# Attention and expert kernel on one core: VectorE's side steps pause around GpSimd's split, and three score maxima move to each half's head

**Profile.** The page is one execution under the profiler, slowest core; times in us unless marked ns, Lnnn a source line. Parts: engine busy times, 40 slices in busy tenths (PEclk is TensorE's granted clock), DMA queues, the critical chain, the costliest instruction groups (busy, mean ns, idle before and its releaser), DMA issues.

```text
span 1558.0 us, 31827 instructions
## 1 busy us (share of the span) xinstructions
PE 1251.6 (80%) x9085; PEld 725.6 (47%) x9196; DVE 1147.4 (74%) x3374; ACT 886.1 (57%) x2005; POOL 520.4 (33%) x481
## 2 busy tenths in 40 slices
PE   2398897888888798997867777677878788889996
PEld 1244454454444398886212323132323232269996
DVE  5666876877867477885867888788887877647675
ACT  0055554555555466785265756566656556647674
POOL 3201223223121246754222242423333221034654
PEclk9899998999999899998789999898989999999999
DMA  3232112022120223232212121221302020032443
GB/s 115 97 126 84 40 62 99 22 78 83 37 79 16 88 71 92 72 93 70 61 64 79 30 76 46 64 61 30 93 24 85 24 85 16 1 122 75 119 113 84
DMA packets 99137, 108.16 MB, mean 69 GB/s; under 512 B 15946, under 2 KB 84821, under 8 KB 98779
## 3 DMA queue, kind: packets, MB, share of 16 engines
q1 hardware_dynamic: 89748, 88.97, 18.5%
q0 software_dynamic: 9216, 17.07, 3.4%
HBM read 58.32 MB, written 49.12 MB: 69 GB/s over the span
## 4 chain that ended last, share of the span: by engine, by line
PE 48%; DVE 22%; issue 11%; ACT 8%; DMA 5%; SPq 4%; POOL 1%; DVEq 0%; ACTq 0%; another core or an unknown queue 0%; POOLq 0%
PE ps L1645 8%; PE ps L1836 7%; DVE negmax L1322 7%; PE ps L1856 7%; PE ps L1629 7%; PE ps L1611 6%; ACT shared L805 3%; PE ps L1732 2%; DMA stacks<-maxparts 2%; PE ps L1671 2%; PE ps L1614 2%; SPq L543 1%; DVE xn L998 1%; PE ps L1632 1%; DVE rk L1252 1%
## 5 line engine op out<-in xcount | busy, mean ns | idle before, releaser
L805 ACT ACTIVATE shared<-ps 128x512 f32<-128x512 f32 (+3 forms) x1024 | 500.8, 519 | 428.3 <-PE ps L1632 213.7
L1322 DVE TENSOR_REDUCE negmax<-ps 128x1 f32<-128x512 f32 (+3 forms) x864 | 549.7, 662 | 206.1 <-PE ps L1614 113.4
L1629 PE MATMUL ps<-stacks 128*128 128x512 bf16 (+3 forms) x969 | 334.7, 356 | 85.2 <-ACT shared L805 56.3
L1611 PE MATMUL ps<-stacks 128*128 128x512 bf16 (+3 forms) x968 | 324.8, 362 | 89.5 <-DVE negmax L1322 62.6
L1645 PE MATMUL ps<-shared,vones 128*16 128x512 f32 (+3 forms) x2048 | 239.7, 541 | 5.0 <-ACT oT L813 1.1
L1611 PEld LDWEIGHTS ps<-stacks 128*128 128x128 bf16 x1024 | 103.0, 101 | 294.0 <-DVE negmax L1322 204.5
L1629 PEld LDWEIGHTS ps<-stacks 128*128 128x128 bf16 x1024 | 101.3, 100 | 250.2 <-ACT shared L805 184.2
L761 POOL DMA_INDIRECT expert_rows<-shared,row_ids x160 | 160.4, 1003 | 166.0 <-DVE shared L1529 104.4
L710 POOL DMA_INDIRECT expert_lists<-rec_out,slots x128 | 124.5, 973 | 210.7 <-DVE rec_out L1288 175.9
L1856 PE MATMUL ps<-w,stacks 128*128 (+1 forms) x1280 | 175.6, 279 | 9.2 <-DVE stacks L1515 6.6
L1856 PEld LDWEIGHTS ps<-w,stacks 128*128 128x128 f32 x1280 | 158.6, 194 | 13.1 <-issue 12.2
(11 more groups left out here) (231 smaller groups left out, 1833.0 us busy)
## 6 DMA issues: line engine op xcount, KB each, us to landing
part_blocks<-parts SPq DMA_DIRECT2D x96, 144.0 KB
stacks<-part_blocks SPq DMA_DIRECT2D x64, 216.0 KB
part_blocks<-parts SPq DMA_DIRECT2D x96, 128.0 KB
stacks<-part_blocks SPq DMA_DIRECT2D x64, 192.0 KB
shared<-expert_lists SPq DMA_DIRECT2D x160, 66.0 KB, 2.0
shared<-in_wstream SPq DMA_DIRECT2D x16, 322.0 KB, 4.6
ystage<-expert_rows SPq DMA_DIRECT2D x16, 256.0 KB
stacks<-expert_rows SPq DMA_DIRECT2D x16, 256.0 KB
```

What stands on the lines that cost most here:

```text
L805: nc.scalar.activation(probs[:, quad % 4, h, 0:w], ps[:, SBANKS + i % EBANKS, 0:w], ACT.Exp, scale=SCALE).then_inc(s["exp_done"], 1)
L1322: nc.vector.tensor_reduce(negmax[:, half, :].rearrange("p (g t q) -> p g t q", g=2, q=NT)[:, g, h0:h0 + nh, q], ps[:, i % SBANKS, 0:nh * w ...
L1611: mm = nc.tensor.matmul(ps[:, i % SBANKS, o:o + w], qstacks[odd][:, first_tile(g) + h, q * P:(q + 1) * P], kstacks[odd][:, first_head(g) + ...
L1629: mm = nc.tensor.matmul(st[:, 0:S - q0], kstacks[odd][:, first_head(g) + h, kt * P:(kt + 1) * P], qstacks[odd][:, first_tile(g) + h, q0:S] ...
```

**Starting point.**

| | before |
|---|---|
| device time, median of 3 runs | 1560.13 us (1558.07 to 1564.25) |
| the profiled execution | 1559.87 us, span 1558.0 us |
| TensorE busy / weight loads | 1251.6 us (80%) / 725.6 us (47%) |
| VectorE busy | 1147.4 us (74%) |
| ScalarE busy | 886.1 us (57%) |
| GpSimd busy | 520.4 us (33%) |
| chain that ended last, by engine | PE 48%, DVE 22%, issue 11%, ACT 8%, DMA 5% |

**Task.**

```python
x = x + attn_a(layernorm(x))      # Q, K = rope(x @ Wq.T), rope(x @ Wk.T)
                                  # softmax(causal(Q @ K.T / sqrt(8))) @ V @ Wo.T
x = x + ffn(layernorm(x))         # top 2 of softmax(x @ router.T), gates renormalised,
                                  # relu(x @ w1[e].T + b1[e]) @ w2[e].T + b2[e]
h = log_map0(layernorm(x))        # attn_b: x * arcsinh(|x| sqrt(c)) / (|x| sqrt(c))
q, k = exp_map0(h @ Wq.T + bq), exp_map0(h @ Wk.T + bk)     # sinh(n)/n per head
q_t, k_t = sqrt(1/c + sum(q*q)), sqrt(1/c + sum(k*k))
x = x + softmax((q_t * k_t.T - q @ k.T) / sqrt(8)) @ v @ Wo.T + bo
x = x + ffn(layernorm(x))
```

**Change tried.** Five edits. In attention b VectorE does all side steps that it can at place 1.68 of a batch and then none until 0.08 of the next; only maxima, and side steps that must be reached, run there (in attention a the two places are 2.0 and -1.0, so nothing pauses). In attention b GpSimd's `split` waits until the list places of batch b-1 are known (`entries_ready`), with many places of `PLACE["b"]` moved. The first three score units of each half (`SBANKS` is 3) get the place 0.0. The remainder of the maxima (`maxrest`) is kept in PSUM, and the bank is released after all four steps of the cut and not after two. The loads of the stacks of attention b's batch 0, in the expert stage before it, are issued at tiles 72 and 75 and not both at 72; the last batch's two list writes go from tiles 27 and 31 to 29 and 32.

```diff
@@ -50,7 +50,7 @@
 LAYERS = 2
 EPS = 1e-5
 MASKED = -1e30
-DVE_STEPS = {"a": (0, 42, 2, 8), "b": (8, 43, 2, 22)}
+DVE_STEPS = {"a": (0, 42, 3, 8), "b": (8, 43, 3, 22)}
 PIECES = {"a": (1, 1, 1, 1), "b": (2, 1, 1, 1)}
 POOL_STEPS = 10
 FFN_STEPS = 35
@@ -92,11 +92,12 @@
           "vproj": 0.24, "normT": 0.38, "proj0": 0.60, "proj1": 0.88, "proj2": 1.12, "proj3": 1.28, "rstd": 1.50,
           "vcopy1": 0.16, "vcopy0": 1.16},
     "b": {"oT0": 0.20, "oT1": 0.31, "oT2": 0.42, "oT3": 0.53, "onormT": 0.66, "oproj": 0.78, "rstd2": 1.02,
-          "norm2T": 1.17, "rec": 1.19, "logits": 1.30, "rexp": 1.56, "rank": 1.70,
-          "vproj": 0.23, "normT": 0.33, "proj0": 0.42, "proj1": 0.52,
-          "square": 0.60, "root": 0.74, "sinh": 0.92, "hypT0": 1.12, "hypT1": 1.24, "hypT2": 1.36, "hypT3": 1.48,
-          "rows": 0.98, "rstd": 1.20, "nc": 1.40, "ln": 1.56,
+          "norm2T": 1.16, "rec": 1.18, "logits": 1.28, "rexp": 1.50, "rank": 1.60,
+          "vproj": 0.23, "normT": 0.33, "proj0": 0.44, "proj1": 0.55,
+          "square": 0.64, "root": 0.78, "sinh": 0.96, "hypT0": 1.20, "hypT1": 1.36, "hypT2": 1.50, "hypT3": 1.64,
+          "rows": 0.90, "rstd": 1.10, "nc": 1.28, "ln": 1.42,
           "vcopy1": 0.16, "vcopy0": 1.16}}
+QUIET = {"a": (2.0, -1.0), "b": (1.68, 0.08)}
 END_PLACE = {"oT0": 0.20, "oT1": 0.31, "oT2": 0.42, "oT3": 0.53, "onormT": 0.66, "oproj": 0.78, "rstd2": 0.96, "norm2T": 1.06,
              "rec": 1.08, "logits": 1.16, "rexp": 1.34, "rank": 1.44, "vcopy1": 0.16}
 ACT_FIRST = ("rec", "rexp", "ln", "square", "root", "sinh", "vcopy0", "vcopy1")
@@ -104,7 +105,7 @@
 
 
 EARLY = {
-    "sp": {("rows", 0): 25, ("rows", 1): 34, ("rows", 2): 46, ("write0", 0): 68, ("write1", 0): 70, ("stack", 0): 72},
+    "sp": {("rows", 0): 25, ("rows", 1): 34, ("rows", 2): 46, ("write0", 0): 68, ("write1", 0): 70, ("stack0", 0): 72, ("stack1", 0): 75},
     "pool": {("rows", 0): 22, ("rstd", 0): 25, ("nc", 0): 28, ("rows", 1): 34, ("rstd", 1): 37, ("nc", 1): 40,
              ("sinh0", 0): 42, ("sinh1", 0): 44, ("rows", 2): 47, ("rstd", 2): 51, ("nc", 2): 54, ("sinh0", 1): 66,
              ("sinh1", 1): 68},
@@ -120,7 +121,7 @@
            ("hypT3", 0): 57, ("vproj", 0): 59, ("normT", 1): 61, ("proj0", 1): 63, ("proj1", 1): 65, ("hypT0", 1): 77,
            ("hypT1", 1): 79, ("hypT2", 1): 80, ("hypT3", 1): 80}}
 LATE = {
-    "pool": {"rstd2": 9, "scatter0": 27, "scatter1": 31},
+    "pool": {"rstd2": 9, "scatter0": 29, "scatter1": 32},
     "dve": {"oT0": 1, "oT1": 2, "oT2": 3, "oT3": 4, "oproj": 8, "rstd2": 12, "logits": 15, "rexp": 20, "rank": 22,
             "count": 26, "numbered": 30, "coded": 34},
     "act": {"onormT": 7, "norm2T": 14, "rec": 14, "rexp": 19},
@@ -136,19 +137,29 @@
     return list(end * (at[:-1] + at[1:]) / (2 * at[-1]))
 
 
-def order(ph, eng, e, s, at, end=SCORES_END):
+def timed(ph, eng, e, s, at, end=SCORES_END):
 
 
     exps = [S + P - (kt * P if ph == "a" else 0) for _ in range(2) for kt in range(NT) for _ in range(4)]
     maxima = [n * ((q + 1) * P if ph == "a" else S) + P for _, q, _, n in UNITS[ph]] + [S + P]
     items = [(p, ("e", i)) for i, p in enumerate(spread(exps, 1.0) if e else [])]
-    items += [(p, ("s", i)) for i, p in enumerate(spread(maxima, end) if s else [])]
+    items += [(p if i >= SBANKS else 0.0, ("s", i)) for i, p in enumerate(spread(maxima, end) if s else [])]
     for p, name in at:
         if eng == "dve":
             items.append((p, ("ahead", name)))
         lag = 0.0 if eng == "act" and name in ACT_FIRST else LAG[eng]
         items.append((min(p + lag, 1.0), ("side", name)))
-    return [item for _, item in sorted(items, key=lambda it: it[0])]
+    return sorted(items, key=lambda it: it[0])
+
+
+def order(*args):
+
+    return [item for _, item in timed(*args)]
+
+
+def places_of(*args):
+
+    return [p for p, _ in timed(*args)]
 
 
 def batch_order(ph, eng, half, prev, following):
@@ -157,7 +168,12 @@
     names += (PREP[ph] + PREP_END[ph] if following >= 2 else []) + (NORM[ph] if following >= 3 else [])
     place = PLACE[ph] if following else END_PLACE
     at = [(place[name] - half, name) for name in names if half <= place[name] < half + 1]
-    return order(ph, eng, True, following >= 1 or not half, at)
+    items = order(ph, eng, True, following >= 1 or not half, at)
+    if eng == "dve":
+        place = QUIET[ph][0] - 1 if half else QUIET[ph][1]
+        n = sum(p < place for p in places_of(ph, eng, True, following >= 1 or not half, at))
+        items.insert(n, ("quiet" if half else "resume", None))
+    return items
 
 
 def prologue_order(ph, eng):
@@ -245,7 +261,6 @@
         vstage = sb("vstage", [P, NT, D])
         vones = sb("vones", [P, NT, H, 16])
         negmax = sb("negmax", [P, 2, 2 * 4 * NT])
-        maxrest = sb("maxrest", [32, P])
         maxparts = sb("maxparts", [32, 2, 3, P], BF16)
         shared = sb("shared", [P, 2 * 4 * 2 * S])
         probs = shared[:].rearrange("p (a h n) -> p a h n", a=4, h=4)
@@ -607,9 +622,8 @@
                             write_parts("b", c, True, (0, 1))
                         if name == "write1":
                             write_parts("b", c, True, (2,))
-                        if name == "stack":
-                            stack("b", c, c, 0, True)
-                            stack("b", c, c, 1, True)
+                        if name[:5] == "stack":
+                            stack("b", c, c, int(name[5]), True)
                     if n == 1:
                         for c in last_at("load", tile):
                             load_last(c)
@@ -718,6 +732,7 @@
 
             def batch(ph, b, odd, prev, following):
 
+                s = att[ph]
                 if following >= 3 and ph == "b":
                     add_expert_rows(b + 3)
                 if following >= 2 and ph == "b":
@@ -729,6 +744,8 @@
                     if ph == "b":
                         log_roots(b + 3)
                 if following >= 2:
+                    if ph == "b" and prev:
+                        pool.wait_ge(s["entries_ready"], b)
                     split(pool, pool_chain[ph], ph, b + 2, False)
                 if prev:
                     scatter_entries(ph, b - 1)
@@ -1326,21 +1343,27 @@
                     return
                 chain = chains[ph][2]
                 chain.round(2 * b + half)
-                m = ps[0:32, i % SBANKS, 0:P]
+                m, maxrest = ps[0:32, i % SBANKS, 0:P], ps[0:32, i % SBANKS, P:2 * P]
                 chain.link(nc.vector.tensor_copy(maxparts[:, half, 0, :], m))
-                nc.vector.tensor_tensor(maxrest[:], m, maxparts[:, half, 0, :], ALU.subtract).then_inc(s["max_done"], 1)
-                dve.wait_ge(s["max_done"], base + i + 2)
-                chain.link(nc.vector.tensor_copy(maxparts[:, half, 1, :], maxrest[:]))
-                nc.vector.tensor_tensor(maxparts[:, half, 2, :], maxrest[:], maxparts[:, half, 1, :],
-                                        ALU.subtract).then_inc(s["maxparts_ready"], 1)
+                chain.link(nc.vector.tensor_tensor(maxrest, m, maxparts[:, half, 0, :], ALU.subtract))
+                chain.link(nc.vector.tensor_copy(maxparts[:, half, 1, :], maxrest))
+                ins = nc.vector.tensor_tensor(maxparts[:, half, 2, :], maxrest, maxparts[:, half, 1, :], ALU.subtract)
+                ins.then_inc(s["maxparts_ready"], 1)
+                dve.wait_ge(s["maxparts_ready"], 2 * b + half + 1)
+                dve.sem_inc(s["max_done"], 1)
                 chain.end()
 
-            def part(ph, b, half, sequence, flows):
+            def part(ph, b, half, sequence, flows, steps=True):
 
                 for kind, i in sequence:
+                    if kind == "quiet":
+                        for flow in flows:
+                            flow.some(1000)
+                    if kind in ("quiet", "resume"):
+                        steps = kind == "resume"
                     if kind == "s":
                         maximum(ph, b, half, i)
-                        for flow, n in zip(flows, PIECES[ph]):
+                        for flow, n in zip(flows, PIECES[ph] if steps else ()):
                             flow.some(n)
                     owner = 0 if i in POST else 2 if i == "vproj" else 3 if i in NORM[ph] else 1
                     if kind == "ahead":
@@ -1354,7 +1377,7 @@
                          Pieces(*([add_v_bias(b + 1)] if following >= 1 and ph == "b" else [])),
                          Pieces(*([norm(ph, b + 3)] if following >= 3 else []))]
                 for half in range(2):
-                    part(ph, b + half, 1 - half, batch_order(ph, "dve", half, prev, following), flows)
+                    part(ph, b + half, 1 - half, batch_order(ph, "dve", half, prev, following), flows, half == 1)
                 for flow in flows:
                     flow.finish()
```

**Forecast.** In attention b neither TensorE nor VectorE was taken as full; they hold each other up, with GpSimd's split stopping VectorE hardest. 1560 - 21 - 8 + 7 = 1538 us, 8 times in 10 between 1520 and 1551 us.

**Outcome.** Change in run time: -2.9%.

The changed kernel takes 1515.3 us (median of 4 runs, 1513.32 to 1517.31), the kernel before 1559.5 us in the same comparison. The ratio is 0.9711, with a 95% interval from 0.9687 to 0.9736: 44 us less, where 22 us were forecast.

The account below looks back on a forecast made before the run.

Parts of the forecast that it names:

- VectorE's small steps are held by the split and free after the change: Attention b: under GpSimd's split tiny VectorE steps take 3.56, 1.35 and 1.18 us, not 0.17; placing list places earlier avoids this.
- Five splits with 28 us of stalls: Attention b: stalls of 17.8, 6.7 and 5.9 us over five splits, less honest work, make 28 us of VectorE time.
- TensorE catches up with a quarter of it: Attention b: TensorE can catch up with part of the 28 us of stalls, so 75%, 21 us, counts as saved.
- Three score units ahead of the first exponential save 8 us: Start of each half: three early score units fill about a fifth of some 45 us of maxima transfer and queue, 8 us.
- Bunched steps and the later bank release cost 7 us: Side steps in one piece before the pause cost 6 us, the later release of the maxima's bank 1 us.
- The case for the other side: Attention b: starved ScalarE loses 3 us in each of 16 halves, late split 4 us a batch; 1566 us, slower 0.04.

**Why the prediction was right in its cause and wrong in its size.**

The forecast was 1538 us, 22 us less than before: 21 us of stalls saved, 8 us from score units at each half's head, less 7 us for bunched steps and a later release of a bank. Measured were 1515.3 us, 44 us less. By the runs the stalls give 34 to 37 us, the new places of queries and keys 7.5 us, and the other two terms nothing that shows.

**The main cause of the gain is that VectorE's steps with all operands in SBUF no longer stand still under GpSimd's split in attention b: 33.7 us of stalls before, none after.** The split is three whole-tile operations of 4.07, 1.89 and 4.06 us. Before the change a VectorE step that needed only SBUF (an addition of two 128x4 tiles, usually 0.17 us) took up to 3.6 us when it met one of them, and ended within 0.05 us of its end. Four kernels measure what such stalls cost. Stalls are summed as the time over the same step's undisturbed time:

| kernels compared | stalls under the split, us | VectorE busy, us | time, us |
|---|---|---|---|
| split's wait for the list places added alone to the kernel before | -16.8 | -20.9 | -16.1 |
| the wait taken out of the changed kernel | +18.3 | +21.6 | +19.3 |
| the cut's remainder put into SBUF in the changed kernel | +31.1 | +29.7 | +34.5 |
| the whole change | -33.7 | -37.5 | -44.2 |

A stall is paid in full: 1.0 to 1.1 us of time for 1 us of stall in the first three. So by this price 34 to 37 us of the whole change's 44 us are stalls, and the new places of the queries' and keys' transposes are worth another 7.5 us: with the old ones the changed kernel took 1522.8 us.

What is inside this price was not taken apart. TensorE's clock moves with the stalls: its mean granted clock over attention b, as a share of the upper of its two levels (2.4 GHz), was 0.94 before and 0.96 after, 0.93 with the cut's remainder in SBUF, and 0.95 with the split's wait added alone or taken out. The 128x512 matmul of the score units took 404 ns on average before, 391 ns after and 402 ns with the remainder in SBUF, that of the transposed scores 402, 395 and 404 ns. At 480 of each, the difference between before and after is some 10 us of TensorE work (an estimate from these means), and no run keeps the clock fixed while the stalls go.

Point by point:

- *VectorE's small steps are held by the split and free after the change: right.* It was read from steps of 3.56, 1.35 and 1.18 us where 0.17 us was normal, and the runs with and without the wait confirm it.
- *Five splits with 28 us of stalls: too few.* There are six. The first batch of attention b has no routing steps, and its split at 822 us met the norm's steps. The kernel before, GpSimd's last operation of that split and VectorE:

```profile
828.24 4.06 POOL L434 TENSOR_TENSOR parts<-work,parts 72x2048 bf16<-72x2048 f32 x1
...
824.84 1.28 DVE L1059 TENSOR_TENSOR lm<-lm 128x4 f32<-128x4 f32 x1
826.64 1.54 DVE L1063 COPY_PREDICATED lm<-lm_small,lm 128x4 f32<-128x4 int32 x1
828.70 3.62 DVE L1066 TENSOR_TENSOR lm<-lm,rstd 128x4 f32<-128x4 f32 x1
```

  That is 5.9 us more, so 33.7 us. In the changed kernel the norm's steps are done before that split (the step of 3.62 us runs at 821.4 us and takes 0.15 us, the split starts at 829.6 us), and so they are in the runs without the pause and without the split's wait. That leaves the norm's own new places, which were not tried alone. The row was in the window that the prediction quoted from, as a mean of 855 ns over five.
- *TensorE catches up with a quarter of it: wrong.* This is the step that failed most: of 28 us of stalls only 75%, 21 us, were counted as saved, and 34 to 37 us were there. The discount had no row behind it, and one against it: the longest step has 18.5 us on the chain that ended last, as much as its 17.8 us of busy time, so none of it was hidden. Why TensorE doesn't catch up is argued and not shown: three score banks hold under 2 us of maxima, less than the longest stall. It isn't that TensorE has no idle time, for in attention b it is busy in 450 of 540 us after the change.
- *The new places of queries and keys: in no term.* Before the change TensorE stood 15.8 us in six places at the first transpose of the expanded queries and keys, until VectorE had them ready (`hyp`). The prediction never asked what the new places do to TensorE's own order. Putting the old ones back brought 15.7 us of wait and 7.5 us of time.
- *Three score units ahead of the first exponential save 8 us: wrong.* Without them the changed kernel took 1511.1 us, not more. In attention b they shorten TensorE's wait for the rows of the maxima from 12.1 to 6.9 us, but it waits 5.6 us longer for ScalarE. An idle gap that a transfer ends was taken for time that can be had.
- *Bunched steps and the later bank release cost 7 us: not found.* Without the bunching and the pause the time is 1515.0 us. The later release was not tried alone. Attention a, where it applies too, is 2.1 us longer, but it differs by 1.5 us also between two kernels with the same code there (433.0 us before, 431.5 us with only the split's wait added).
- *The case for the other side, 1566 us, is added up wrong.* The prediction also gave a way in which the change would lose: 3 us in each of the 16 halves of attention b, by a starved ScalarE, and 4 us a batch behind the later split. The halves alone would be 48 us, which on top of 1538 us is 1586 us and not 1566. None of it shows: the six halves with a split are 7.4 to 8.8 us shorter, the others 3.5 us longer in sum.

What the prediction did not see at all is that two parts need each other. Delaying the split alone gives 16 us (1544.5 us), since it then meets the cut of the maxima. The remainder in PSUM takes the cut out of its reach: with the delay and all else, but the remainder in SBUF, the kernel took 1549.8 us. In the diff the remainder in PSUM looks like a detail.

The Trainium skill, "SBUF — State Buffer", section "Who interferes with whom", says that VectorE and GpSimd share one pair of SBUF ports as an exclusive lock, that `tensor_tensor` contends when both inputs are in SBUF and the GpSimd instruction reads SBUF, and copies and casts in their two-port modes, and that the one issued second blocks until the first is done. This case's traces agree: under the split, all of whose operations read SBUF, subtractions with all operands in SBUF took up to 4.17 us and casts up to 3.92 us, and the steps of the cut with one operand in PSUM 0.28 us at the same place.

Left open: the two stack loads at different tiles, which were not tried alone. The stretch from the last cut of attention a to the first of b, in which they lie, is 251.2 us before and 251.3 us after, but 245.9 to 251.4 us in the variants of the changed kernel that keep them, so a few us in one stretch of one trace say little. The nine other halves of attention b, 3.5 us longer after the change, are about as long as before (322.1 us) in four variants that keep the later release of the bank: 321.8 us without the head units, 322.3 us without the pause, 321.7 us with the old places of queries and keys and 322.9 us without the split's wait.

**What to carry to other kernels.**

When a tiny VectorE step takes as long as the rest of a GpSimd operation, list every step that falls under such operations, in all batches and the first one too, and charge it in full if the two engines around it take turns. Before moving the GpSimd work, look at what it will meet at its new place: the steps that ran on here had an operand in PSUM, were reductions, or, in one case, a reciprocal. A pause on the other engine is not needed if a wait on its last step does the same. Ask too of every moved step what the engine that consumes it, in its own order, does meanwhile.

**What the runs showed that was not expected.**

- Which steps are held: under the split, `TENSOR_TENSOR` with two SBUF inputs (3.6 and 4.17 us), `CAST` from SBUF to SBUF (2.46 and 3.91 us) and one `COPY_PREDICATED` (1.54 us). Not held: `TENSOR_REDUCE` (0.68 us from PSUM as elsewhere, 0.15 to 0.18 us from SBUF) and, in the kernel before, a 128x4 `RECIPROCAL` from SBUF, 0.16 us under GpSimd's cast.
- Small steps are not spared: one of 4 values a row took up to 3.92 us, one of 128 values 4.17 us, each held until GpSimd's operation ended.
- GpSimd's operations hardly notice: 4.05 to 4.08 us for the subtractions in every run, and 1.89 us for the cast, or 1.97 us where it followed the held cast of VectorE.
- A TensorE wait seen in the trace is worth between nothing and half: 5.2 us of waiting for the rows of the maxima was worth nothing, 15.7 us for `hyp` was worth 7.5 us. A stall of VectorE was worth 1.0 to 1.1 times its length.
